# 16-head attention in one launch: stacked pieces transferred without waits for one another, no zero rows, new orders of the engines

## The diff under test

Six things are done, all in the attention stage.

- `stack` no longer waits for the piece before it to land. Pieces 0 and 5 wait for shifted scores of two sequences earlier instead (the readers of the buffer), and `split_high` and `split_low` wait for the pieces that read `c_part`.
- The first scores contract over rows 0 to 95 only, so the zero rows, their buffer, its memset and their transfers are gone.
- The orders of all five engines and the table of PSUM banks are new; the largest lag is 3 where it was 2.
- The waits in front of each step are those that the new orders need.
- The first scores of a sequence begin with piece 5 and wait for stacks 0, 1 and 2 there, and for stacks 3, 4 and 5 at piece 14.
- In SyncE's order, stack 3 belongs to the next turn, and row of maxima 0 stands between stacks 1 and 2.

```diff
-C_TENSOR_ORDER = [(2, "shifted", 27), (1, "scores", 6), (2, "turn_back", 0), (2, "shifted", 26),
...
-                  (1, "turn_max", 3), (1, "values", 0), (1, "shifted", 29), (1, "shifted", 28), (0, "scores", 2)]
+C_TENSOR_ORDER = [(2, "scores", 7), (2, "scores", 8), (3, "values", 2), (1, "scores", 5), (2, "shifted", 9),
+                  (2, "scores", 9), (2, "shifted", 3), (2, "shifted", 0), (2, "shifted", 4), (2, "scores", 12),
+                  (3, "turn_back", 2), (2, "shifted", 5), (2, "turn_max", 1), (2, "scores", 13), (2, "scores", 23),
...
+                  (1, "scores", 10), (2, "shifted", 11), (0, "turn_x"), (2, "shifted", 13), (1, "scores", 6),
+                  (2, "shifted", 7), (2, "shifted", 8), (2, "shifted", 19), (1, "scores", 0), (0, "project", 0),
+                  (2, "shifted", 1), (1, "scores", 11), (2, "turn_max", 2), (0, "project", 1), (2, "turn_max", 3),
+                  (2, "shifted", 10), (3, "turn_back", 3), (2, "shifted", 14), (2, "shifted", 12),
+                  (1, "scores", 14), (1, "scores", 3), (2, "shifted", 16), (2, "shifted", 17), (2, "values", 0),
+                  (1, "scores", 1), (2, "shifted", 18), (2, "shifted", 15), (1, "scores", 22), (2, "shifted", 20),
...
+                  (2, "shifted", 22), (2, "values", 1), (1, "turn_max", 0), (2, "shifted", 31), (1, "scores", 15),
...
+                  (2, "turn_back", 1), (2, "shifted", 35), (1, "scores", 18), (2, "shifted", 37),
+                  (2, "shifted", 30)]
...
-C_SYNC_ORDER = [(1, "stack", 5), (1, "max_row", 0), (0, "stack", 0), (1, "max_row", 1), (0, "stack", 1),
-                (0, "stack", 2), (1, "max_row", 2), (0, "stack", 3), (1, "max_row", 3), (0, "stack", 4)]
+C_SYNC_ORDER = [(2, "max_row", 1), (1, "stack", 3), (2, "max_row", 3), (2, "max_row", 2), (0, "stack", 0),
+                (0, "stack", 1), (1, "max_row", 0), (0, "stack", 2), (0, "stack", 5), (0, "stack", 4)]
...
-    ZERO = sb("c_zero", [4, HALF // 2 * L], BF16)
...
-    stacked = [Step(sem("c_stacked%d" % j), n) for j, n in enumerate((160, 96, 48) * 2)]
+    stacked = [Step(sem("c_stacked%d" % j), n) for j, n in enumerate((144, 96, 48) * 2)]
...
                 if k == 0:
                     sp.wait_ge(high_ready.sem, high_ready.at(i))
+                    if i >= 2:
+                        sp.wait_ge(t_ps.sem, t_ps.at(i - 2, 15))
                 elif k == 1:
-                    sp.wait_ge(stacked[0].sem, stacked[0].at(i))
                     sp.wait_ge(low_ready.sem, low_ready.at(i))
-                elif k == 2:
-                    sp.wait_ge(stacked[1].sem, stacked[1].at(i))
-                elif k == 3:
-                    sp.wait_ge(stacked[2].sem, stacked[2].at(i))
-                elif k == 4:
-                    sp.wait_ge(stacked[3].sem, stacked[3].at(i))
                 elif k == 5:
-                    sp.wait_ge(stacked[4].sem, stacked[4].at(i))
-                if wanted == 0:
-                    sp.dma_start(QS[n][KM:KM + 4, slots, :].rearrange("p h t -> p (h t)"), ZERO[:])\
-                        .then_inc(stacked[k].sem, 16)
+                    if i >= 2:
+                        sp.wait_ge(t_ps.sem, t_ps.at(i - 2, 30))
...
             def split_high(i):
-                p.wait_ge(qk_ready.sem, qk_ready.at(i, 0))
+                p.wait_ge(qk_ready.sem, qk_ready.at(i, 1))
+                if i >= 1:
+                    p.wait_ge(stacked[3].sem, stacked[3].at(i - 1))
...
             def split_low(i):
                 p.wait_ge(high_ready.sem, high_ready.at(i))
+                if i >= 1:
+                    p.wait_ge(stacked[4].sem, stacked[4].at(i - 1))
+                    p.wait_ge(stacked[5].sem, stacked[5].at(i - 1))
...
-                q, key, at = QS[i % 2][:, pair, :], KS[i % 2], C_BANK["scores", k]
+                q, key, at = QS[i % 2][0:KM, pair, :], KS[i % 2][0:KM, :, :], C_BANK["scores", k]
...
+                elif k == 5:
+                    pe.wait_ge(stacked[0].sem, stacked[0].at(i))
+                    pe.wait_ge(stacked[1].sem, stacked[1].at(i))
+                    pe.wait_ge(stacked[2].sem, stacked[2].at(i))
                     if i >= 1:
                         pe.wait_ge(max_ready.sem, max_ready.at(i - 1, 18))
...
                 elif k == 14:
-                    pe.wait_ge(stacked[5].sem, stacked[5].at(i))
-                    pe.wait_ge(max_ready.sem, max_ready.at(i, 0))
...
+                    pe.wait_ge(stacked[3].sem, stacked[3].at(i))
+                    pe.wait_ge(stacked[4].sem, stacked[4].at(i))
+                    pe.wait_ge(stacked[5].sem, stacked[5].at(i))
```

More of the change, by code:

```diff
@@ L1018 @@
[L1018 to L1024, removed]
@@ L1045 @@
[L1045 to L1061, removed]
@@ new lines @@
+C_TENSOR_ORDER = [(2, "scores", 7), (2, "scores", 8), (3, "values", 2), (1, "scores", 5), (2, "shifted", 9),
+                  (2, "scores", 9), (2, "shifted", 3), (2, "shifted", 0), (2, "shifted", 4), (2, "scores", 12),
+                  (3, "turn_back", 2), (2, "shifted", 5), (2, "turn_max", 1), (2, "scores", 13), (2, "scores", 23),
+                  (3, "values", 3), (2, "shifted", 6), (2, "shifted", 2), (2, "scores", 21), (1, "project_v"),
+                  (1, "scores", 10), (2, "shifted", 11), (0, "turn_x"), (2, "shifted", 13), (1, "scores", 6),
[4 more added lines that the diff above has]
+                  (1, "scores", 1), (2, "shifted", 18), (2, "shifted", 15), (1, "scores", 22), (2, "shifted", 20),
+                  (3, "turn_o"), (2, "shifted", 21), (1, "scores", 2), (1, "scores", 17), (2, "shifted", 29),
+                  (1, "scores", 4), (2, "shifted", 23), (2, "shifted", 28), (3, "out"), (2, "shifted", 24),
+                  (2, "shifted", 26), (2, "turn_back", 0), (1, "scores", 16), (2, "shifted", 27),
+                  (2, "shifted", 22), (2, "values", 1), (1, "turn_max", 0), (2, "shifted", 31), (1, "scores", 15),
+                  (2, "shifted", 25), (2, "shifted", 32), (1, "scores", 19), (2, "shifted", 33), (1, "scores", 20),
+                  (2, "shifted", 36), (2, "shifted", 34), (2, "shifted", 38), (2, "shifted", 39),
+                  (2, "turn_back", 1), (2, "shifted", 35), (1, "scores", 18), (2, "shifted", 37),
+                  (2, "shifted", 30)]
@@ new lines @@
+C_VECTOR_ORDER = [(0, "stats"), (3, "divide", 1), (2, "maxima", 20), (2, "maxima", 18), (2, "maxima", 7),
+                  (2, "maxima", 8), (1, "maxima", 5), (2, "maxima", 9), (2, "maxima", 12), (2, "split_max", 1),
+                  (2, "maxima", 13), (3, "divide", 2), (2, "maxima", 23), (2, "maxima", 21), (1, "maxima", 10),
+                  (1, "maxima", 6), (1, "maxima", 0), (1, "maxima", 11), (2, "split_max", 2), (2, "split_max", 3),
+                  (3, "divide", 3), (1, "maxima", 14), (1, "maxima", 3), (1, "maxima", 1), (1, "maxima", 22),
+                  (1, "maxima", 2), (1, "maxima", 17), (1, "maxima", 4), (3, "add"), (3, "next_stats"),
+                  (1, "maxima", 16), (2, "divide", 0), (1, "split_max", 0), (1, "maxima", 15), (1, "maxima", 19)]
@@ new lines @@
+C_SCALAR_ORDER = [(3, "take_out", 2), (2, "exponentials", 9), (2, "exponentials", 3), (2, "exponentials", 0),
+                  (2, "exponentials", 4), (2, "exponentials", 5), (3, "take_out", 3), (2, "exponentials", 2),
+                  (2, "exponentials", 6), (1, "take_v"), (2, "exponentials", 11), (0, "turned"),
+                  (2, "exponentials", 13), (2, "exponentials", 8), (2, "exponentials", 7), (2, "exponentials", 19),
+                  (2, "exponentials", 1), (0, "take_qk", 0), (0, "take_qk", 1), (2, "exponentials", 10),
+                  (2, "exponentials", 14), (2, "exponentials", 16), (2, "exponentials", 17),
+                  (2, "exponentials", 12), (2, "take_out", 0), (2, "exponentials", 18), (2, "exponentials", 20),
+                  (2, "exponentials", 21), (3, "turned_out"), (2, "exponentials", 15), (2, "exponentials", 23),
+                  (2, "exponentials", 29), (2, "exponentials", 24), (2, "exponentials", 26),
+                  (2, "exponentials", 28), (2, "exponentials", 27), (2, "exponentials", 22), (2, "take_out", 1),
+                  (2, "exponentials", 31), (2, "exponentials", 25), (2, "exponentials", 32),
+                  (2, "exponentials", 33), (2, "exponentials", 36), (2, "exponentials", 38),
+                  (2, "exponentials", 34), (2, "exponentials", 35), (2, "exponentials", 39),
+                  (2, "exponentials", 37), (2, "exponentials", 30)]
@@ new lines @@
+C_BANK = {("scores", 7): 6, ("scores", 8): 0, ("values", 2): 1, ("scores", 5): 5, ("shifted", 9): 3,
+        ("scores", 9): 6, ("shifted", 3): 0, ("shifted", 0): 1, ("shifted", 4): 2, ("scores", 12): 4,
+        ("turn_back", 2): 3, ("shifted", 5): 6, ("turn_max", 1): 7, ("scores", 13): 0, ("scores", 23): 2,
+        ("values", 3): 5, ("shifted", 6): 0, ("shifted", 2): 4, ("scores", 21): 6, ("project_v",): 1,
```

(196 more changed lines are left out.)

242 lines of the change are left out of this document (67 added, 175 removed).

## What the kernel has to compute

```python
def _L1_attn_ref(hidden_states, w_attn, b_attn, w_proj, b_proj):
    B, S, E = hidden_states.shape        # 8, 512, 128
    H = N_HEAD                           # 16
    D = E // H                           # 8
    qkv = hidden_states @ w_attn.T + b_attn
    q, k, v = jnp.split(qkv, 3, axis=-1)
    split = lambda t: t.reshape(B, S, H, D).transpose(0, 2, 1, 3)
    q, k, v = (split(q), split(k), split(v))
    w = jnp.einsum('bhnd,bhmd->bhnm', q, k) * jax.lax.rsqrt(float(D))
    w = jnp.where(mask > 0, w, NEG)      # mask: lower triangle
    w = jax.nn.softmax(w, axis=-1)
    attn = jnp.einsum('bhnm,bhmd->bhnd', w, v)
    attn = attn.transpose(0, 2, 1, 3).reshape(B, S, E)
    return attn @ w_proj.T + b_proj

x = L0_attn_x
x = x + _L0_attn_ref(_layernorm(x), ...)
x = x + _L0_ffn_ref(_layernorm(x), ...)
x = x + _L1_attn_ref(_layernorm(x), ...)   # the layer that the change touches
x = x + _L1_ffn_ref(_layernorm(x), ...)
```

## The kernel as it stood

| | before |
|---|---|
| median of 3 runs | 1717.43 us (1715.86 to 1717.93) |
| profiled execution, its time | 1714.61 us |
| its span in the trace | 1712.9 us |
| TensorE matmul, busy | 1338.3 us (78%) |
| VectorE, busy | 1180.6 us (69%) |
| GpSimd, busy | 1057.1 us (62%) |
| ScalarE, busy | 884.3 us (52%) |

### One profiled run, no edit

The page is one execution under the profiler, slowest core; times in us unless marked ns, Lnnn a source line. Parts: engine busy times, 40 slices in busy tenths (PEclk is TensorE's granted clock), DMA queues, the critical chain, the costliest instruction groups (busy, mean ns, idle before and its releaser), DMA issues. The chain is left out here.

```text
span 1712.9 us, 38179 instructions
## 1 busy us (share of the span) xinstructions
PE 1338.3 (78%) x15421; PEld 923.1 (54%) x15421; DVE 1180.6 (69%) x2766; ACT 884.3 (52%) x1543; POOL 1057.1 (62%) x1070
## 2 busy tenths in 40 slices
PE   2788788344552378888889569999999999999986
PEld 1566556223432245555555236666666666666664
DVE  2888888598885266776777256777777777777753
ACT  2666565123231045665656345666666666666652
POOL 3888876154445244564564377777777777777760
PEclk8799899667776689999999889999999999999999
DMA  3000000000000111111110200000000000000000
GB/s 105 1 1 1 1 1 1 0 0 0 0 0 2 38 36 37 38 38 38 38 37 16 81 2 5 5 6 5 5 6 5 6 5 5 11 11 11 12 11 23
DMA packets 34775, 27.66 MB, mean 16 GB/s; under 512 B 15025, under 2 KB 32626, under 8 KB 34610
## 3 DMA queue, kind: packets, MB, share of 16 engines
q1 hardware_dynamic: 34610, 25.34, 4.8%
HBM read 8.02 MB, written 2.10 MB: 6 GB/s over the span
## 5 line engine op out<-in xcount | busy, mean ns | idle before, releaser
L2087 POOL TENSOR_TENSOR d_ss<-d_ss,mhalf 128x16 f32<-128x16 f32 x64 | 187.6, 2931 | 5.3
L1347 ACT ACTIVATE c_pt<-banks 128x512 f32<-128x512 f32 x256 | 141.7, 603 | 66.8 <-PE banks L1640 66.5
L1542 PE MATMUL banks<-c_ks,c_qs 128*128 128x384 bf16 (+3 forms) x512 | 123.1, 315 | 61.6 <-DMA c_qs<-c_part 57.6
L2092 POOL TENSOR_TENSOR d_qa<-d_qa,d_qb 128x1024 f32<-128x1024 f32 x64 | 150.5, 2362 | 0.0
L1479 POOL TENSOR_SCALAR_AFFINE_SELECT c_pt<-c_pt 128x384 f32<-128x384 f32 x128 | 66.7, 521 | 131.4 <-ACT c_pt L1347 131.4
L2279 PE MATMUL banks<-d_wq,d_ht 128*128 128x512 f32 x256 | 128.8, 628 | 16.5 <-DVE d_qb L1968 9.6
L431 POOL TENSOR_TENSOR a_yh<-a_yh,a_tp 128x511 f32<-128x511 f32 (+2 forms) x96 | 115.9, 1213 | 20.3 <-ACT a_tp L483 15.1
L2098 POOL TENSOR_TENSOR d_qn<-d_qa,d_ss 128x1024 f32<-128x1024 f32 x64 | 121.7, 1902 | 2.3
L1206 DVE TENSOR_REDUCE c_mx<-banks 128x2 f32<-128x1024 f32 x64 | 78.1, 1221 | 64.7 <-PE banks L1543 63.7
L2164 ACT ACTIVATE d_sq<-banks 128x1024 f32<-128x1024 f32 x64 | 65.6, 1025 | 104.1 <-PE banks L2279 104.1
L1979 DVE TENSOR_REDUCE d_ss<-d_sq 128x16 f32<-128x1024 f32 x64 | 77.7, 1215 | 47.6 <-ACT d_sq L2164 47.6
(11 more groups left out here) (295 smaller groups left out, 4219.7 us busy)
## 6 DMA issues: line engine op xcount, KB each, us to landing
c_qs<-c_part SPq DMA_DIRECT2D x96, 64.0 KB
c_ks<-c_part SPq DMA_DIRECT2D x192, 32.0 KB
out<-x SPq DMA_DIRECT2D x8, 256.0 KB, 2.6
d_hs<-y SPq DMA_DIRECT2D x64, 31.8 KB
d_w<-in_d_w SPq DMA_DIRECT2D x2, 857.0 KB, 10.3
d_wq<-in_d_wq SPq DMA_DIRECT2D x2, 832.0 KB, 6.3
c_qs<-c_mhl SPq DMA_DIRECT2D x64, 4.0 KB
d_hs<-y SPq DMA_DIRECT2D x48, 0.2 KB
```

The source lines that it names most:

```text
L1347: last = a.activation(PT[:, slot, block_at:block_at + 512], banks[:, at, :], ACT.Exp)
L1542: pe.matmul(to, q[:, t * P:(t + 1) * P], key[:, 2 * pair + j, 0:(t + 1) * P], start=True, stop=False)
L2087: p.tensor_tensor(SS[:, 2, t, :], SS[:, 1, t, :], g["mhalf"][:, 0:2 * H2], ALU.pow)\
L2092: p.tensor_tensor(QA[:, t % 2, :], QA[:, t % 2, :], QB[:, t % 2, :], ALU.add)\
```

## Expected

The prediction took TensorE to set the pace in the attention stage's steady part; 21 us of waits plus 4 us in the fill minus 5 us of drain gave 20 us less, 1697 us, 8 times in 10 between 1681 and 1715.

## On the chip

The edit saved 3.3% of the run time.

| | before | after |
|---|---|---|
| median | 1716.64 us (4 runs in the comparison) | 1660.44 us (1657.47 to 1661.79, 4 runs) |
| ratio to before | | 0.967, 95% interval 0.9653 to 0.9687 |
| span of the profiled execution | 1712.9 us | 1655.8 us |
| TensorE matmul, busy | 1338.3 us (78%) | 1327.3 us (80%) |
| mean time from one sequence's GpSimd cast to the next one's, steady part | 44.5 us | 37.8 us |

The change made the kernel faster by 3.3%, 56 us. The next layer's first matmul starts at 971.94 us before and at 915.78 us after, 56.2 us earlier, so all of it lies in the attention stage. One turn is the time from GpSimd's cast of `c_qk` for one sequence to that for the next. The steady part holds the casts from 640 us on: before, five turns from 650.33 to 872.72 us, and after, four from 659.48 to 810.53 us.

The account below looks back on a forecast made before the run.

Parts of the forecast that it names:

- The direction: Whole kernel, by a change in the attention stage only: faster by over 0.2%, chance 0.80.
- Step 1: Attention stage, steady part: two thirds of TensorE's 32 us of waits for stacked pieces and shifted scores go, 21 us.
- Step 2: Attention stage, TensorE's clock: the prediction's sum has no term for it.
- Step 3: Attention stage, fill: two landings and one zero transfer go, some 4 us of a 20.6 us wait.
- Step 4: Attention stage, drain: the order spans four sequences instead of three, one more partly filled turn, 5 us charged.
- Step 5: Attention stage, first scores: contraction over fewer rows, counted as nothing.
- The forecast's case for a slower kernel: Attention stage: SyncE's new waits keep landings late, the 32 us stay, drain costs 5 us more, about 1722 us; slower: 0.13.

## Afterwards

### Why the change was worth more than forecast

The forecast was a gain of 20 us, with 1681 us as its lower end; 56 us were measured, 1660.44 us. The direction held, and so did the cause named for it, pieces that wait for one another to land. What failed is how that cause acts: the forecast took TensorE, busy 35 of 40 us, to set the pace and the waits to be gaps in its work, while a closed ring through SyncE's queue set it.

In what follows a turn is the time from one sequence to the next in the steady part, taken between GpSimd's casts of the queries and keys: 44.5 us before, 37.8 us after. A piece is one of the six stacked copies of a sequence, which SyncE issues as transfers.

**The main cause.** Before, each of the six stack pieces of a sequence but the first waited in SyncE's queue for the one before to land. With nothing but these waits removed from the kernel before, it took 1682.45 us, a ratio of 0.9792 (0.9770 to 0.9815): 35.7 us of the 56, and a turn of 40.1 us. With nothing but these waits put into the changed kernel, it took 1690.41 us, 0.9831: 28 us lost, and a turn of 40.3 us. With the zero rows removed first, removing the waits as well took the kernel from 1700.63 to 1670.28 us, 32 us. So the waits are worth 28 to 36 us, whatever surrounds them. The zero rows come next: removed on top of the waits, they took the kernel from 1682.45 to 1670.28 us, 12.5 us. The rest up to 1660.44 us, about 8 us, is left to the new orders with their table of banks; with the waits in place they were worth 12 us (1700.63 to 1690.41 us). The Trainium skill, "DMA: Bandwidth & Descriptors", section "Anatomy of one DMA", puts a transfer's fixed cost at about 2 us, most of it completion, for transfers issued by GpSimd; here SyncE issued them, and its last piece of a first half was issued until 758.04 and had landed by 759.85 us, 1.8 us later, so the trace agrees in size.

**Step 1: of 32 us of waits in TensorE's steady part two thirds go, 21 us.** This was the step that failed most, as TensorE did not set the pace. The waits were read over 640 to 900 us, which is 5.8 turns of 44.5 us, but the pipeline has about 7 such intervals: 32.1 / 5.8 = 5.5 us a turn. Over five whole turns TensorE stood idle for 25.5 us, 5.1 us a turn, or 36 us over seven. And nothing remained instead of a third: TensorE is at 40.00 of 40 us after. The third was taken off for SyncE's new order, without following the queue. Following it in the kernel before shows a closed ring, a chain of work that comes back to its own start one sequence later: from SyncE's first piece to the last landing 36.1 us, then scores, projection, copy, cast and subtraction 8.7 us, then the next first piece, 44.83 us a turn. Time out of that queue comes off every turn, until TensorE's own 37.8 us are reached: with only the zero rows removed from the kernel before, 1.3 us of issues a turn, the turn went from 44.5 to 42.8 us; with their transfers put back into the changed kernel it stayed at 37.8 us.

**Step 2: no term for the clock.** The forecast took TensorE's busy time as fixed. Before, a turn held 44.5 less 5.1 = 39.4 us of busy time, after 37.8 us with the same matmuls. The granted clock is the likely reason. After TensorE stood for 2.0 us, until 777.93 us, its granted clock was 0.68 and then 0.50 in the next two stretches of 2 us, while the projections ran. Seven such stretches lie between 640 and 900 us. With only the waits for landings removed there is none from 641 to 879 us, and a turn holds 37.3 us of busy time, 2.1 us less than before with the same orders. From the kernel before to the kernel after it is 1.6 us less, which is 11 us over seven turns that no row of waits shows; matmul busy time fell by 11.0 us over the whole launch (1338.3 to 1327.3 us). Together the turn lost 6.7 us, 47 us over seven.

**Step 3: the fill gives some 4 us.** From SyncE's first stack issue to the first score it is 18.1 us before (562.30 to 580.43) and 14.4 us after (559.69 to 574.05): 3.7 us, right. What was missed, a term put at nothing, lies ahead of it: the memset of the zero rows. With the zero rows' memset on GpSimd, VectorE's scaling of one 128x128 tile took 13.82 us in the set-up; without it 1.77 us, and the rows of ones were issued 3.6 us earlier (15.8 against 12.2 us after the stage's first VectorE instruction). Of these, 1.7 us are that GpSimd's last memset ended so much earlier (12.1 against 13.8 us); the rest comes through the scaling: in the kernel before, TensorE's product of the scaled tile and VectorE's copy of it ended last, and the rows of ones waited for them. The scaling took 13.8 us in each of the three profiled kernels that keep that memset and 1.77 us in each of the four without it, under old and new orders alike.

**Step 4: the longer pipeline costs 5 us in the drain.** Not seen as a net loss. The stage became 57.1 us shorter from its first VectorE instruction to the next layer's first matmul; 47 us are the turns, 7.3 us everything up to the first score, which leaves 2.8 us for the rest of the fill and the drain together, as a gain. From the last sequence's cast to the next layer's first matmul it did become longer, 99.2 us before (872.72 to 971.94) and 105.3 us after (810.53 to 915.78), 6.0 us; but the first three turns came faster, 30.1, 36.1 and 36.9 us, below the 37.8 us of the steady part, where before they took 46.0, 45.4 and 44.4 us. So the forecast charged the longer drain and left out the faster fill that goes with it. No run changed the lag alone.

**Step 5: nothing for contracting over 96 rows in place of 128.** Right: 327 ns for the form with 384 columns in both. The zero rows' worth is in the transfers and in the set-up: taken out of the kernel before alone, they gave 16.7 us (1700.63 us), and put back into the changed kernel, they cost 6 us (1666.2 us) at an unchanged turn of 37.8 us.

**The forecast's case for a slower kernel**, that new waits of SyncE would make the pieces land as late as before (1722 us), did not happen; SyncE's new waits for shifted scores came to 16.4 us over the stage, while TensorE stayed at 40 of 40 us in the steady part:

```profile
SPq L1393 <- PE banks L1651: 15.5, 6, 2.7
...
SPq L1407 <- PE banks L1651: 0.9, 3, 0.3
```

What stays open: how much of the new orders' 8 us is the row of maxima ahead of the second half (with the old orders and the waits for landings gone SyncE stood 0.8 us for it in the turn looked at), and how much the projections' place or the table of banks; no run separated them.

### What to carry to other kernels

Before a share of some idle time is booked as gain, follow the chain that ends it once around: if it comes back to itself through a queue (here SyncE's transfers, 36.1 of 44.8 us), what is taken from that queue comes off every turn, down to the busiest engine's own time; the same edit takes nothing more off a turn once that floor is reached, as the zero transfers showed (42.8 for 44.5 us before, 37.8 us with and without them after). Read idle time per turn and multiply by all the turns, not by those in the window, and look in short windows for busy time at half the clock behind the waits: it goes with them. A longer pipeline drains longer but also fills faster; charge both. The pieces here write disjoint rows, so they needed no order among themselves: the reader waits for all of them.

### What was not expected of the hardware

VectorE's scaling of a 128x128 tile took 13.82 us beside four back-to-back memsets of GpSimd and 1.77 us beside three. VectorE's rows of the kernel before and of the kernel after:

```profile
529.70 13.82 DVE L1141 TENSOR_SCALAR c_bv<-consts_sb,c_vec_sb 128x128 f32<-128x128 f32 x1
540.05 3.47 DVE L1144 MEMSET c_ks<- 128x4096 uint32 x1
```

```profile
530.63 1.77 DVE L1141 TENSOR_SCALAR c_bv<-consts_sb,c_vec_sb 128x128 f32<-128x128 f32 x1
531.28 1.76 DVE L1142 MEMSET c_va<- 128x2048 f32 x1
```

and GpSimd's of the kernel before:

```profile
529.58 1.79 POOL L1422 MEMSET c_zero<- 4x2048 bf16 x1 [5.04 <-POOLq L2587]
531.33 1.79 POOL L1423 MEMSET c_va<- 128x2048 f32 x1
533.07 3.50 POOL L1424 MEMSET c_qs<- 128x4096 bf16 x1
536.52 6.91 POOL L1425 MEMSET c_ks<- 128x8192 bf16 x1
```

The scaling ends at 543.52, with GpSimd's last memset at 543.43. VectorE's records overlap, and the four of its set-up end together at 543.51 to 543.52 us, so the times of the single memsets are rough. That the scaling itself ended late is sure: TensorE's matmul that reads its result began at 543.57 us before and at 532.46 us after. The rows of ones follow, the kernel before first:

```profile
545.45 5.47 SPq L1372 DMA_DIRECT2D c_ks<-in_ones  x8
```

```profile
542.80 5.47 SPq L1383 DMA_DIRECT2D c_ks<-in_ones  x8
```

The Trainium skill, "SBUF — State Buffer", section "Who interferes with whom", says that a VectorE instruction in a two-port mode, which a `tensor_scalar` can enter, and one of GpSimd exclude each other: whoever issues first has the shared ports for the whole instruction, and the other is blocked. The trace agrees that VectorE was held, though it does not show the mode, but here it was held through four instructions in a row, and in the kernel after only through one (GpSimd's memset of 1.80 us from 530.52). Why the extra memset makes this difference is not settled.

The clock did not fall after every wait, nor only after the longer ones: after 2.9 us of idle time until 759.88 us the windows show 1.00, after 2.0 us until 777.93 us they show 0.50.
